# GpSimd makes the masks of the second attention, with two other rearrangements, in an eight-stage transformer kernel

## What was changed

GpSimd makes the bias with the mask of the second attention for batches 1 to 7, one orientation before and one behind the splits of that batch; VectorE keeps batch 0. In the first attention the start is put in another order: other PSUM banks for the first transposes, halves of the weights between the statistics, the first scores before the last projection, four semaphores for the eight bias loads where there were eight. In the last feed-forward the products go from one fp32 pass to three fp16 passes over high and low halves; ScalarE makes the ReLU and the rounded square, VectorE the full square, GpSimd the low half of it, and GpSimd makes the halves of the normalised input, in part during the attention before. The weights' halves are made by VectorE in the stage before.

```diff
                 for b in range(B):
+                    if masked and b:
+                        masks_beside(g, b, 0)
                     for k in range(QK):
                         split_(b, k)
+                    if masked and b:
+                        masks_beside(g, b, 1)
...
-                    if gated and b >= 3:
+                    if b >= 3:
                         lead.halves(g, b - 3)
-                if gated:
-                    lead.halves(g, B - 3)
+                lead.halves(g, B - 3)
...
+            def masks_beside(g, b, k):
+
+                g.wait_ge(mask_in[b % 2], b // 2 * 64 + 64)
+                g.wait_ge(s["masks"], 2 * b + k)
+                wait(g, s["scored"] if k == 0 else s["biased"], PER_BATCH * (b - 1))
+                to = (add_q, add_t)[k][b % 2]
+                g.tensor_scalar(low, raw_m[:, 1 - k, :], 0.0, -BIG, ALU.is_equal, ALU.mult).then_inc(s["hidden_keys"], 1)
+                g.wait_ge(s["hidden_keys"], 2 * (b - 1) + k + 1)
+                g.tensor_tensor(to, low, raw_b[:, 1 - k, :], ALU.add).then_inc(s["masks"], 1)
...
-                    if masked and b + 1 < B and n in (4, 6):
-                        masks(v, b + 1, n // 2 - 2)
```

The start of the first attention (GpSimd, TensorE, VectorE):

```diff
-                for k in range(1, CHUNKS):
-                    nm.power(g, 2 * k, 2 * k + 2)
...
+                nm.power(g, 2, 4)
                 for k in range(JOBS):
                     split_(0, k)
-                    if k == 3:
-                        contexts(1)
+                    if k in (1, 2):
+                        nm.power(g, 2 * k + 2, 2 * k + 4)
+                contexts(1)
...
-                        nm.turn(pe, 2 * c, 2 * c + 2, bank[c])
-                pe.wait_ge(s["keys"], 1)
-                pe.matmul(bank[TR][:, 0:E0], ones, key2, start=True, stop=True).then_inc(s["keys"], 1)
-                pe.wait_ge(nrm_xt, nm.ready(B - 1))
-                pe.wait_ge(eyes_ready, 3)
-                for u in range(AHEAD):
+                        nm.turn(pe, 2 * c, 2 * c + 2, bank[TURNS[c]])
+                    if k == JOBS - 2:
+                        pe.wait_ge(s["keys"], 1)
+                        pe.matmul(bank[TR][:, 0:E0], ones, key2, start=True, stop=True).then_inc(s["keys"], 1)
+                        pe.wait_ge(eyes_ready, 3)
+                        scores(0)
+                for u in range(1, AHEAD):
                     scores(u)
                     if u == 1:
                         maxima(0)
+                pe.wait_ge(nrm_xt, nm.ready(B - 1))
...
+                nm.scale(v, 0, 2)
+                halves(0)
+                for k in range(1, CHUNKS):
+                    v.wait_ge(x_in[k], 16)
+                    nm.stats(v, 2 * k, 2 * k + 2)
+                    if k >= 2:
+                        nm.scale(v, 2 * k - 2, 2 * k)
+                    if k == 2:
+                        halves(1)
                 low(0)
+                low(1)
                 nm.scale(v, B - 2, B)
-                halves(0)
-                low(1)
-                halves(1)
                 low(2)
                 halves(2)
```

The last feed-forward:

```diff
+            def halves(g, k):
+                cols = slice(k * S, (k + 1) * S)
+                g.wait_ge(nrm_xt, nm.ready(k))
+                g.tensor_copy(x16[:, 0, cols], xn_t[:, cols]).then_inc(s["x16"], 1)
+                g.wait_ge(s["x16"], 2 * k + 1)
+                g.tensor_tensor(x16[:, 1, cols], xn_t[:, cols], x16[:, 0, cols], ALU.subtract).then_inc(s["x16"], 1)
...
-                    pe.matmul(bank[INNER[m % 2]][:, :], fc_t[:, t * P:(t + 1) * P], xn_t[:, c * CHUNK:(c + 1) * CHUNK],
-                              start=True, stop=True).then_inc(s["inner"], 1)
+                    for k, (w, xk) in enumerate(PASSES):
+                        last = pe.matmul(bank[INNER[m % 2]][:, :], fc16[:, w, t * P:(t + 1) * P],
+                                         x16[:, xk, c * CHUNK:(c + 1) * CHUNK], start=k == 0, stop=k == 2)
+                    last.then_inc(s["inner"], 1)
...
-                    act.activation(acted[:, m % RING, :], bank[INNER[m % 2]][:, :], ACT.Relu).then_inc(s["acted"], 1)
+                    wait(act, s["low"], m - RING + 1)
+                    act.activation(acted[:, m % RING, :], bank[INNER[m % 2]][:, :], ACT.Relu, scale=1 / SCALE)\
+                       .then_inc(s["acted"], 1)
+                    act.wait_ge(s["acted"], m + 1)
+                    wait(act, s["down"], m - HIDS + 1)
+                    act.activation(hid16[0][:, m % HIDS, :], acted[:, m % RING, :], ACT.Square).then_inc(s["high"], 1)
...
-                    a = acted[:, m % RING, :]
-                    v.tensor_tensor(hid[:, m % RING, :], a, a, ALU.mult).then_inc(s["hidden"], 1)
...
+                    v.scalar_tensor_tensor(hid[:, m % RING, :], bank[INNER[m % 2]][:, :], 1 / SCALE, acted[:, m % RING, :],
+                                           ALU.mult, ALU.mult).then_inc(s["hidden"], 1)
...
+            def pool(g):
+                for m in range(len(units)):
+                    if m == TURN_AT + 1:
+                        for k in (B - 2, B - 1):
+                            halves(g, k)
+                    g.wait_ge(s["hidden"], m + 1)
+                    g.wait_ge(s["high"], m + 1)
+                    g.tensor_tensor(hid16[1][:, m % HIDS, :], hid[:, m % RING, :], hid16[0][:, m % HIDS, :], ALU.subtract)\
+                     .then_inc(s["low"], 1)
```

More of the change, by code:

```diff
@@ L204, in build @@
         w0_in = [sem(f"w0_in{k}") for k in range(4)]
-        biast_in = [sem(f"biast_in{g}") for g in range(GROUPS)]
-        biasq_in = [sem(f"biasq_in{g}") for g in range(GROUPS)]
+        biast_in = [sem(f"biast_in_{g}") for g in ("first", "rest")]
+        biasq_in = [sem(f"biasq_in_{g}") for g in ("first", "rest")]
         eyes_ready = sem("eyes_ready")
@@ L494, in ready, with narrow_attention @@
                 eng.wait_ge(g_t, self.base["turned"] + k + 1)
-        def narrow_attention(layer, nm, late, ahead, after, lead=None):
-            gated = lead is not None
+        def narrow_attention(layer, nm, late, ahead, after, lead):
+            gated = layer == 1
             masked = layer == 1
@@ L523, in narrow_attention @@
                 "sixteen",
-            ) if k not in (("sixteen",) if masked else ("masks", "biased"))}
+                "hidden_keys",
+            ) if k not in (("sixteen",) if masked else ("masks", "biased", "hidden_keys"))}
             ctx_in = [sem(L + f"ctx_in{p}") for p in range(2)]
@@ L1050, in wide_attention @@
             S_BANK, W_BANK, O_BANK, PR_BANK, TR = (0, 1), (2, 3), 4, (5, 6), 7
+            TURNS = (O_BANK, TR) + W_BANK
             s_pair, w_pair = psum[:, 0:2 * HW], psum[:, 2 * HW:4 * HW]
@@ L1177, in pool @@
                     g.dma_start(bias_q[:, HG * k:HG * k + HG, :], io["bias0_q"][:, HG * k:HG * k + HG, :])\
-                     .then_inc(biasq_in[k], 16)
+                     .then_inc(biasq_in[min(k, 1)], 16)
                 for p in range(2):
@@ L1279, in scores @@
                                       kh[b % 2][rows, n, :], start=m == 0, stop=False, skip_group_check=True)
-                    if b == 0 and n % 2 == 0:
-                        pe.wait_ge(biasq_in[n // 2], 16)
+                    if b == 0 and n in (0, 2):
+                        pe.wait_ge(biasq_in[n // 2], 16 * (GROUPS - 1 if n else 1))
                     for c, (h, _, _) in enumerate(heads_of(n)):
@@ L1360, in tensor @@
                 pe.wait_ge(eye_in, 16)
-                nm.turn(pe, 0, 2, bank[0])
+                nm.turn(pe, 0, 2, bank[TURNS[0]])
                 for k in range(JOBS):
@@ L1416, in scalar @@
                 act.activation(warm, half[:, 0:8], ACT.Exp)
-                nm.copy(act, 0, 1, bank[0])
+                nm.copy(act, 0, 1, bank[TURNS[0]])
                 def high(a, z, src):
@@ L1460, in scalar @@
                         n = k // 3 + 1
-                        high(2 * n, 2 * n + 2, bank[n])
+                        high(2 * n, 2 * n + 2, bank[TURNS[n]])
                 maxima(0)
@@ L1491, in vector @@
                 nm.stats(v, 0, 2)
[L1492 to L1497, removed]
+                v.wait_ge(eye_in, 16)
+                v.tensor_copy(eye16, eye).then_inc(eyes_ready, 1)
                 def low(k):
@@ L1502, in low @@
                     v.wait_ge(s["x_high"], k + 1)
-                    src = bank[k][:, (a - 2 * k) * S:2 * S].rearrange("p (b s) -> p b s", s=S)
-                    v.tensor_tensor(x16[:, a:z, 1, :], src, x16[:, a:z, 0, :], ALU.subtract).then_inc(nrm_xt, z - a)
+                    of = bank[TURNS[k]][:, (a - 2 * k) * S:2 * S].rearrange("p (b s) -> p b s", s=S)
+                    v.tensor_tensor(x16[:, a:z, 1, :], of, x16[:, a:z, 0, :], ALU.subtract).then_inc(nrm_xt, z - a)
                 def halves(k):
@@ L1554, in weigh @@
                     wait(v, s["exps"], u - 1)
-                    if u < NP and n % 2 == 0:
-                        v.wait_ge(biast_in[n // 2], 16)
```

(72 more changed lines are left out.)

12 lines of the change are left out of this document (4 added, 8 removed).

## The computation

```python
def _L1_xattn_ref(query, key, value, mask, chemical_bias, Wq, bq, Wk, bk, Wv, bv, Wo, bo):
    ...
    scores = jnp.einsum('bhqd,bhkd->bhqk', q, k) / SCALE
    scores = scores + chemical_bias[:, None, :, :]
    scores = jnp.where(mask == 0, -jnp.inf, scores)
    attn = jax.nn.softmax(scores, axis=-1)
    out = jnp.einsum('bhqk,bhkd->bhqd', attn, v)
    out = out.transpose(0, 2, 1, 3).reshape(B, S, D)
    return out @ Wo.T + bo

def _L3_ffn_ref(x, fast_b, w_fc, w_proj, u, v, gate):
    ...
    h = _bitlinear(x, w_fc) + gate * (x @ v.T @ fast_b.T @ u.T)
    r = jnp.maximum(h, 0.0)
    return _bitlinear(r * r, w_proj)
```

## Baseline

| what | value |
|---|---|
| time, median of 3 runs (range) | 1483.47 us (1482.46 to 1484.54) |
| profiled execution: time, span | 1486.71 us, 1484.8 us |
| busy share of the span: PE, DVE, ACT, POOL | 90%, 70%, 60%, 57% |
| granted TensorE clock, mean | 0.953 |
| chain that ended last, by engine | PE 60%, DVE 25%, issue 6%, POOL 5%, ACT 3% |
| second attention, row maxima, L906 on DVE | 1217 ns each |
| second attention, bias added, L923 on DVE | 1220 ns each |
| second attention, 128x512 split on POOL, L631 and L635 | 1041 and 1160 ns each |
| last feed-forward, ReLU 128x512 from PSUM, L2583 on ACT | 0.60 us each |
| last feed-forward, square 128x512, L2598 on DVE | 0.69 us each |

### One profiled run, no edit

One profiled execution on the slowest core, in us unless ns is written; L12 is line 12 of the kernel. 1 busy time (PEld: TensorE's weight loads), 2 busy tenths in 40 slices (PEclk: granted clock), 3 DMA queues, 4 the chain that ended last, 5 costly groups with the idle time before them and its releaser, 6 DMA issues.

```text
span 1484.8 us, 37087 instructions
## 1 busy us (share of the span) xinstructions
PE 1332.3 (90%) x14502; PEld 814.5 (55%) x14502; DVE 1044.2 (70%) x2518; ACT 889.8 (60%) x1471; POOL 844.3 (57%) x819
## 2 busy tenths in 40 slices
PE   5799999997879999999978889986988899799988
PEld 3465666665657777777733334333666466344435
DVE  6788888888744344434758899986798376677764
ACT  4587777774769999999834444432234232456552
POOL 6588878776758999999845234302353020565420
PEclk9899999999999999999979999987989699799999
DMA  8000000000013110000100111000000000000000
GB/s 275 6 8 9 9 9 9 2 2 16 30 33 98 61 35 24 28 28 20 60 5 33 33 65 33 30 1 29 1 3 10 1 1 1 8 9 5 6 1 29
DMA packets 26081, 39.63 MB, mean 27 GB/s; under 512 B 7314, under 2 KB 13364, under 8 KB 25428
## 3 DMA queue, kind: packets, MB, share of 16 engines
q1 hardware_dynamic: 25364, 35.58, 7.3%
q0 software_dynamic: 576, 2.10, 0.7%
HBM read 38.72 MB, written 1.05 MB: 27 GB/s over the span
## 4 chain that ended last, share of the span: by engine, by line
PE 60%; DVE 25%; issue 6%; POOL 5%; ACT 3%; DMA 0%; SPq 0%; POOLq 0%; DVEq 0%; ACTq 0%
PE bank L1852 10%; PE bank L1793 10%; DVE sbuf L906 5%; PE bank L753 4%; PE bank L2318 2%; PE bank L1251 2%; PE bank L705 2%; PE bank L2076 2%; POOL sbuf L1205 2%; DVE sbuf L330 2%; PE bank L1355 2%; PE bank L2297 2%; DVE sbuf L923 2%; PE bank L680 2%; PE bank L1283 2%
## 5 line engine op out<-in xcount | busy, mean ns | idle before, releaser
L1803 ACT ACTIVATE sbuf<-bank,sbuf 128x512 f32<-128x512 f32 (+1 forms) x512 | 322.8, 684 | 28.5 <-PE bank L1793 16.5
L1823 POOL TENSOR_TENSOR sbuf<-sbuf 128x512 f16<-128x512 f32 x256 | 305.2, 1201 | 54.2 <-ACT sbuf L1803 53.1
L1852 PEld LDWEIGHTS bank<-sbuf 128*128 128x128 f16 x3072 | 193.8, 98 | 66.8 <-issue 7.2
L310 POOL TENSOR_TENSOR sbuf<-sbuf 128x2 f32<-128x2 f32 (+1 forms) x48 | 39.7, 828 | 328.7 <-DVE sbuf L305 328.7
L1852 PE MATMUL bank<-sbuf 128*128 128x128 f16 x3072 | 214.2, 220 | 6.5 <-DVEq L1940 6.5
L1793 PE MATMUL bank<-sbuf 128*128 128x512 f16 x768 | 207.9, 380 | 0.0
L906 DVE TENSOR_REDUCE sbuf<-bank 128x4 f32<-128x1024 f32 x128 | 156.3, 1221 | 55.0 <-PE bank L705 43.2
L1935 DVE SCALAR_TENSOR_TENSOR sbuf<-bank,sbuf 128x128 f32<-128x128 f32 x256 | 71.7, 341 | 165.2 <-PE bank L1852 165.0
L1205 POOL TENSOR_TENSOR sbuf<-sbuf 128x512 f16<-128x512 f32 x128 | 148.2, 1179 | 56.9 <-ACT sbuf L1448 56.8
L753 PE MATMUL bank<-sbuf 128*32 128x256 f32 x2048 | 141.1, 395 | 1.6 <-ACT sbuf L853 1.6
L853 ACT ACTIVATE sbuf<-sbuf 128x1024 f32<-128x1024 f32 x64 | 67.6, 1057 | 100.1 <-DVE sbuf L923 100.1
(11 more groups left out here) (310 smaller groups left out, 2681.9 us busy)
## 6 DMA issues: line engine op xcount, KB each, us to landing
sbuf<-w SPq DMA_DIRECT2D x32, 256.0 KB, 2.9
sbuf<-bias_t SPq DMA_DIRECT2D x4, 1024.0 KB, 14.7
sbuf<-ctx_t SPq DMA_DIRECT2D x24, 128.0 KB, 2.4
sbuf<-bias_q POOLq DMA_DIRECT2D x4, 512.0 KB, 11.1
sbuf<-mask_t SPq DMA_DIRECT2D x8, 256.0 KB, 2.7
sbuf<-bias_t SPq DMA_DIRECT2D x8, 256.0 KB, 3.1
sbuf<-mask_q SPq DMA_DIRECT2D x8, 256.0 KB, 3.7
sbuf<-bias_q SPq DMA_DIRECT2D x8, 256.0 KB, 4.0
```

The source lines that it names most:

```text
L1803: last = act.activation(to, bank[u % 4][:, :], ACT.Gelu, bias=b1[u // U][:, u % FT0:u % FT0 + 1], scale=1 / SCALE)
L1823: g.tensor_tensor(hid16[1][:, u % BUFS, :], hid[:, u % 4, :], hid16[0][:, u % BUFS, :], ALU.subtract)\
L1852: last = pe.matmul(bank[4 + out_no % 2][:, j * P:(j + 1) * P], hid16[h][:, u % BUFS, j * P:(j + 1) * P], w2_16[p][:, w, f * D:(f + 1) * D] ...
```

## Expected

The prediction took VectorE and TensorE, both close to full, to bound the second attention, and summed what three places give back: 1483.5 - 10 (masks) - 4 (start) - 3 (last feed-forward) = 1466.5 us, range 1458 to 1476.

## Measured

Change in run time: -1.2%.

The changed kernel takes 1465.26 us (median of 4, 1461.97 to 1470.28); the kernel before 1482.97 us (median of 4). The ratio is 0.9877, 95% interval 0.9853 to 0.9901: faster by 1.2%. The profiled execution is the fastest of the four, 1461.97 us with a span of 1460.2 us.

What follows compares the result with a forecast made beforehand.

Steps and rivals of the forecast that it cites:

- the masks: Second attention: mask steps leaving VectorE's chain free at most 16.5 us over seven batches; 60% counted, about 10 us.
- the start: Start of the kernel: weight halves made while inputs arrive and first scores before the last chunk return about 4 us.
- the last feed-forward: Last feed-forward: three fp16 passes take the pace from 1.75 to 1.4 us a unit, 3 us net.
- The strongest way to the other side: Second attention and last feed-forward: GpSimd holds TensorE up, giving back 30 us, about 1496 us; slower by over 0.2%: 0.04.

## Review

### Why the prediction was right

The predicted 1466.5 us was met (1465.26 us; 1482.97 us before), but by luck: the sum was 10 us for the masks, 4 for the start and 3 for the last feed-forward, the first was too large, the other two too small, and the largest part of the gain came from a place that it had read wrongly. Each part was measured twice: by the time of a kernel with that part alone, and by a mark in the trace of the whole change, where the parts are 5.1, 7.3 and 5.3 us.

- **The start (forecast 4 us) is the main cause.** The first output addition of the first attention comes 7.3 us earlier (105.3 to 98.0 us), and with the new start alone the kernel took 1477.21 us against 1487.14, a ratio of 0.9933 (0.9908 to 0.9958), 10 us. The prediction took its 4 us from two stretches of 1.95 and 1.91 us that the chain of waits calls "issue" and read them as VectorE standing still. VectorE's timeline shows an operation of 2.06 us running in the first and one of 2.02 us in the second. The idle time lay elsewhere: 6.76 us before 23.3 us, in which VectorE waited for a transpose. In the new start VectorE is busy there with statistics, scalings and weights' halves, 9.8 us of the 10 from 20 to 30 us. With the first scores put back behind the projections, the first output addition still came at 99.9 us, against 98.6 with the whole new start and 105.3 to 107.0 with the old: the rest of the new order, the halves among it, brings nearly all of it.

- **The masks (forecast 10 us) gave 5.1 us in the trace.** The move alone took 1482.36 us against 1487.14, ratio 0.9975 (0.9961 to 0.9990), 3.7 us. The step that failed is not the one that the prediction discounted. It held 2.4 us of mask work a batch to be on the chain (for seven batches 16.8 us, where it writes 16.5) and counted 60% of it, since TensorE is the second limit: with the masks of seven batches left out, a batch went from 29.07 to 27.36 us, which is 1.7 of 2.4 us, 71%. One mask had been made while TensorE had other work to do: where it stood on the chain for 1.2 us, transposes and scores of 0.6 us stand now. The step that failed is another, that GpSimd's work on the masks stays off the path because the masks are wanted late: it takes 3.2 us a mask, and with it a batch takes 28.37 us, 1.0 us more than without. The scaling of the next norm on VectorE, two operations of 128x128 from SBUF to SBUF, went from 340 to 1126 ns each at the median. It meets GpSimd's splits of the queries and keys, which now come behind the first mask of the batch.

- **That this is the reason, and no missing slack of TensorE, shows in three runs.** Without the masks the scaling is back at 338 ns at the median. With the first mask made in the 7 us in which GpSimd has nothing to do, all work the same, the scaling is at 337 ns at the median and a batch at 27.65 us. With the scaling given to GpSimd the batch stays at 28.32 us, and the delay goes to another VectorE operation from SBUF to SBUF, the cut of the row maxima, whose mean goes from 303 to 526 ns (275 without the masks). In that kernel a cut, of 8 elements a partition, begun 0.05 us behind a split on GpSimd, ended 0.04 us behind it, after 1.03 us. The reductions and additions that read PSUM took 1220 ns with and without the masks on GpSimd. Not every GpSimd instruction holds VectorE up: inside the 1.94 us of the mask's first step (the comparison and product) the two operations of a cut took 0.32 and 0.20 us. The Trainium skill states a rule for this (SBUF — State Buffer, "SBUF: two separate sides"): one port pair is shared by VectorE and GpSimd, as "an exclusive lock, not a bandwidth split", and a VectorE operation in a two-port mode, or with two SBUF inputs while GpSimd reads SBUF, waits for the whole of a GpSimd instruction that started first. The traces agree with that rule for the splits, and not for the mask's first step, where the second operation of the cut has two SBUF inputs and was not held up; which mode VectorE's operations run in, no trace shows.

- **The last feed-forward (forecast 3 us) gave 5.3 us in the trace,** and alone 4.0 us (1482.41 us against 1487.14, ratio 0.9973, 0.9948 to 0.9998). The pace was forecast as 1.4 us a unit by ScalarE; VectorE's squares follow one another at 1.32 us, which is TensorE's 0.65 + 0.67 us, so TensorE still sets it and ScalarE, with 0.60 + 0.63 us of work, just fits beneath.

- **The strongest way to the other side, GpSimd holding TensorE up,** came in a mild form: in the second attention not by lateness of GpSimd's results but through VectorE, and for 1.0 us a batch, not 2; in the last feed-forward the chain that ended last does run over GpSimd's low halves of the squares, but TensorE waited only 0.14 us for the last of them.

The three parts alone multiply to 0.9881, and the whole gave 0.9877, 0.9879 and 0.9898 the three times it was measured. The errors of the terms cancelled: the masks brought 5 to 6 us less than forecast, the start 3 to 6 and the last feed-forward 1 to 2 us more.

### What to carry to other kernels

Work that is moved from VectorE to GpSimd can cost more than GpSimd's time: it pushes GpSimd's other instructions to a later moment, and a short VectorE operation from SBUF to SBUF that meets them there can wait for the end of one. Look at the durations of those short operations, before and after, and put the moved work where GpSimd stands idle; here that brought a batch from 28.37 to 27.65 us. A piece that the chain calls "issue" is idle time only if the engine's timeline shows no operation running through it. When a sum is met, check its terms one by one: here each part alone, and a mark in the trace for each, was needed to see that all three were mis-sized.

### What the runs showed of the hardware

- GpSimd takes 1946 ns for the comparison and product of 128x512 int32 to fp32 that VectorE does in 428 ns, and 1267 ns for the addition that VectorE does in 693 ns. The estimate had been 2.2 us for a mask; it takes 3.2 us.

```profile
L911 POOL TENSOR_SCALAR sbuf<-sbuf x14: 1936/1946/1956, 752.3 to 951.0; 128x512 f32<-128x512 int32 x14
...
L913 POOL TENSOR_TENSOR sbuf<-sbuf x14: 1260/1267/1302, 754.3 to 953.0; 128x512 bf16<-128x512 f32 x7, 128x512 f32<-128x512 f32 x7
```

- VectorE and GpSimd held each other up in both directions: a cut of 8 elements took 1.03 us behind a GpSimd split that had begun 0.05 us earlier, and a split took 2.03 us, against 1.24 for the one before it, behind a VectorE split of the weights that had begun 0.20 us earlier.
- GpSimd scales 128x128 fp32 with two column operands in 800 ns; VectorE in 340 ns when nothing is beside it.
- TensorE's granted clock between the retention and the last attention differs from one execution to the next of the same kernel: that part took 163.2, 170.1 and 166.7 us in three traces of the changed kernel, with mean clocks of 0.91 and 0.67 between 1150 and 1170 us in the first two. What decides it stays open; TensorE was busy for 12.73 us of the 20 from 1130 to 1150 us, in which the clock falls, in both.
